# Maxima of the gated product two units at a time, and the residual add split between VectorE and GpSimd

**Profile.** How to read it: one execution, slowest core, us unless ns; L and a number is a source line. 1 busy time by engine, 2 the same in 40 slices (tenths; PEclk the granted TensorE clock), 3 DMA queues, 4 the chain that set the end, 5 groups by cost and what they waited for, 6 DMA issues and landing times.

```text
span 1018.3 us, 14915 instructions
## 1 busy us (share of the span) xinstructions
PE 914.5 (90%) x4985; PEld 641.3 (63%) x4990; DVE 686.3 (67%) x1674; ACT 470.5 (46%) x880; POOL 268.4 (26%) x239
## 2 busy tenths in 40 slices
PE   4689999999999999999999999999989977666794
PEld 3466767677777777676767677777756543334352
DVE  3777677766767676767677766767645534888584
ACT  1234453535444444444453535344433135887690
POOL 2212222212131313122222212131312012664087
PEclk9799999999999999999999999999969999999898
DMA  6500000000000000010000000000000000000023
GB/s 177 150 1 18 7 24 1 25 1 24 0 24 0 24 0 24 0 24 13 10 24 0 24 0 24 0 24 0 3 1 1 1 1 1 0 0 1 1 98 118
DMA packets 18140, 22.05 MB, mean 22 GB/s; under 512 B 2765, under 2 KB 14526, under 8 KB 18110
## 3 DMA queue, kind: packets, MB, share of 16 engines
q1 hardware_dynamic: 18110, 21.66, 7.4%
HBM read 16.20 MB, written 5.46 MB: 21 GB/s over the span
## 4 chain that ended last, share of the span: by engine, by line
PE 41%; issue 27%; DVE 12%; POOL 11%; ACT 3%; SPq 2%; DMA 2%; POOLq 0%; DVEq 0%; ACTq 0%
PE bank L732 12%; PE bank L721 11%; PE bank L616 6%; POOL wts L1439 4%; PE bank L759 3%; PE bank L557 2%; POOL arena L1413 2%; DVE arena L1096 2%; DVE arena L1271 1%; POOL wts L1448 1%; POOL arena L1401 1%; PE bank L602 1%; DVE arena L1244 1%; PE bank L661 1%; POOL wts L1441 1%
## 5 line engine op out<-in xcount | busy, mean ns | idle before, releaser
L1401 POOL TENSOR_TENSOR arena<-arena,poolc 128x3 f32<-128x3 f32 (+1 forms) x48 | 38.8, 808 | 487.6 <-DVE arena L1108 487.6
L732 PE MATMUL bank<-wts,arena 128*128 128x256 f32 (+1 forms) x576 | 129.5, 379 | 0.7 <-ACT arena L955 0.7
L616 PE MATMUL bank<-arena,wts 128*128 128x333 f32 x384 | 120.0, 448 | 1.5 <-DVE arena L1174 0.8
L732 PEld LDWEIGHTS bank<-wts,arena 128*128 128x128 f32 (+1 forms) x576 | 100.1, 176 | 24.0 <-issue 1.2
L721 PE MATMUL bank<-arena,wts 128*128 128x333 f32 x384 | 112.9, 450 | 1.2 <-ACT arena L948 0.2
L643 PE MATMUL bank<-wts,arena 128*128 128x256 f32 x384 | 94.2, 389 | 5.2 <-DVE arena L1227 5.2
L721 PEld LDWEIGHTS bank<-arena,wts 128*128 128x128 f32 x384 | 72.2, 191 | 42.1 <-ACT arena L948 9.5
L616 PEld LDWEIGHTS bank<-arena,wts 128*128 128x128 f32 x384 | 71.5, 190 | 30.8 <-DVE arena L1174 1.3
L643 PEld LDWEIGHTS bank<-wts,arena 128*128 128x128 f32 x384 | 70.7, 191 | 29.6 <-DVE arena L1227 11.3
L1259 DVE TENSOR_TENSOR h<-bank,arena 128x256 f32 (+3 forms) x48 | 17.3, 416 | 94.7 <-PE bank L732 94.7
L955 ACT ACTIVATE arena<-bank,b1c 128x333 f32<-128x333 f32 x96 | 51.3, 534 | 39.3 <-PE bank L721 39.3
(11 more groups left out here) (184 smaller groups left out, 1841.2 us busy)
## 6 DMA issues: line engine op xcount, KB each, us to landing
arena<-in_x SPq DMA_DIRECT2D x32, 256.0 KB, 3.5
out<-wts SPq DMA_DIRECT2D x16, 256.0 KB
wts<-in_W SPq DMA_DIRECT2D x2, 768.0 KB, 9.4
arena<-in_txt SPq DMA_DIRECT2D x16, 77.0 KB
out<-wts SPq DMA_DIRECT2D x16, 77.0 KB
arena<-in_w_down SPq DMA_DIRECT2D x1, 704.0 KB, 7.9
arena<-in_w_gate SPq DMA_DIRECT2D x1, 640.0 KB, 7.2
arena<-in_w_up SPq DMA_DIRECT2D x1, 640.0 KB, 6.6
```

The lines of the kernel that those rows point to most:

```text
L616: last = mm(bk[b][:, 0:T], W[:, k, m * P:(m + 1) * P], w.xn[:, k, 0:T], start=(k == 0), stop=(k == KC - 1))
L732: last = mm(bk[2 - t][0:n, 0:D], w.hid[:, k, t0:t0 + n], W2[:, k, :], start=(k == 0), stop=(k == MC - 1), skip_group_check=True)
L1401: g.tensor_tensor(w.rs[:, 0, 0:n], w.pw[:, 0, 0:n], poolc[:, 0:n], ALU.pow).then_inc(sem_r, 1)
```

**Old kernel.**

| what | us |
|---|---|
| median of three runs | 1019.94 (1018.89 to 1020.57) |
| profiled execution | 1020.09, its span 1018.3 |
| a pair in the gated stage, 862.4 to 932.9 | 11.7 to 11.8 |
| last pair of it, 932.9 to 948.8 | 15.9 |
| a pair in the down stage, 974.4 to 1001.2 | 6.6 to 6.8 |
| VectorE maxima L1318, 5 and 6 units | 1.88, 2.23 |
| VectorE clip L1348, L1352; rescale L1360, L1362 | 1.19, 2.08; 0.69, 0.41 |

**Task.**

```python
def _act_fake_quant(x, clip_factor):
    scale = jax.nn.sigmoid(clip_factor) * jnp.max(jnp.abs(x)) / QMAX
    return jnp.clip(_ste_round(x / scale), -QMAX - 1.0, QMAX) * scale
...
xq = _act_fake_quant(x, clip_x[0])                    # x = layernorm(h)
gate = jnp.einsum('bsh,ih->bsi', xq, _weight_fake_quant(w_gate))   # 704 x 256
up = jnp.einsum('bsh,ih->bsi', xq, _weight_fake_quant(w_up))
h = _act_fake_quant(jax.nn.silu(gate) * up, clip_down[0])
return jnp.einsum('bsi,hi->bsh', h, _weight_fake_quant(w_down))    # added to h
```

**Patch.** The maxima (`largest`) go over two units at a time, after units 2, 4, 6, 8 and 10, and over the last unit alone: six instructions for a pair, where there were two. In the down stage VectorE rescales the small third tile first, then the first two, waits until `outbuf` is free, and adds the residual of the third tile itself; GpSimd waits for that (`oh_ready`) and adds the first two.

```diff
-MX_AT = (5, 5)
+NM = (NU + 1) // 2
...
-                    if u == MX_AT[0]:
-                        largest(i, 0, 0, MX_AT[1])
-                largest(i, 1, MX_AT[1], NU)
+                    if u and u % 2 == 0:
+                        largest(i, u // 2 - 1, u - 2, u)
+                largest(i, NM - 1, NU - 1, NU)
...
+                tt(otmp[b][0:TXT, 2, :], bank[1][0:TXT, 0:D], sdrow[0:TXT, :], ALU.mult).then_inc(oe_ready, 1)
                 tt(otmp[b][:, 0:2, :], bank[0][:].rearrange("p (a b) -> p a b", a=2),
-                   sdrow[:].unsqueeze(1).to_broadcast([P, 2, D]), ALU.mult)
-                tt(otmp[b][0:TXT, 2, :], bank[1][0:TXT, 0:D], sdrow[0:TXT, :], ALU.mult).then_inc(ot_ready, 1)
+                   sdrow[:].unsqueeze(1).to_broadcast([P, 2, D]), ALU.mult).then_inc(ot_ready, 1)
+                dve.wait_ge(oe_ready, j + 1)
+                dve.wait_ge(out_done[b], i * 32 + 32)
+                tt(outbuf[b][0:TXT, 2, :], otmp[b][0:TXT, 2, :], h2[0:TXT, j, 2, :], ALU.add).then_inc(oh_ready, 1)
...
-                    pool.wait_ge(ot_ready, j + 5)
+                    pool.wait_ge(oh_ready, j + 1)
                     pool.wait_ge(out_done[b], i * 32 + 32)
-                    g.tensor_tensor(outbuf[b][:, 0:2, :], otmp[b][:, 0:2, :], h2[:, j, 0:2, :], ALU.add)
-                    g.tensor_tensor(outbuf[b][0:TXT, 2, :], otmp[b][0:TXT, 2, :], h2[0:TXT, j, 2, :],
+                    g.tensor_tensor(outbuf[b][:, 0:2, :], otmp[b][:, 0:2, :], h2[:, j, 0:2, :],
                                     ALU.add).then_inc(of_ready, 1)
```

More of the change, by code:

```diff
@@ L124, in fusion_layer @@
         zmax = sb("zmax", [P, B])
-        hmax = sb("hmax", [P, PAIRS * 2])
+        hmax = sb("hmax", [P, PAIRS * NM])
         hid_n = PAIRS * NU * T
@@ L355, in fusion_layer @@
         of_ready = sem("of_ready")
+        oe_ready = sem("oe_ready")
+        oh_ready = sem("oh_ready")
         amax_ready = sem("amax_ready")
@@ L1317, in largest @@
                 dve.wait_ge(hidn_ready, i * NU + b + 2)
-                v.tensor_reduce(hmax[:, bass.ds(i * 2 + half, 1)], hidden[:, i, a:b, :].rearrange("p u t -> p (u t)"),
+                v.tensor_reduce(hmax[:, bass.ds(i * NM + half, 1)], hidden[:, i, a:b, :].rearrange("p u t -> p (u t)"),
                                 AX.X, ALU.max, apply_absolute_value=True).then_inc(hmax_ready, 1)
@@ L1333, in _ @@
             pair_loop(dve, gated)
-            dve.wait_ge(hmax_ready, PAIRS * 2)
+            dve.wait_ge(hmax_ready, PAIRS * NM)
             v.tensor_reduce(sc[:, 0:1], hmax[:], AX.X, ALU.max).then_inc(zmax_ready, 1)
```

**Predicted.** The prediction took GpSimd's loop to bound seven gated pairs, VectorE the last pair and, after the change, the down stage. Savings of 1.3 + 1.5 + 1.3 = 4.1 us gave 1015.8 us, range 1013.2 to 1018.4.

**Outcome.** Faster: a run takes 0.71% less time than it did.

| what | before | after |
|---|---|---|
| median, us | 1020.14 (1018.89 to 1020.57, 4 runs) | 1012.65 (1011.65 to 1013.94, 4 runs) |
| ratio | | 0.9929, 95% interval 0.9912 to 0.9946 |
| profiled execution, us | 1020.09, span 1018.3 | 1011.65, span 1009.9 |

Both traces fall into the same stages; the marks are the start of GpSimd's first rounding and clipping and the end of its last in the gated stage, the start of the reduction that makes the scale (L1337 before, L1339 after), and GpSimd's first and last add of the down stage.

The account below looks back on a forecast made before the run.

Parts of the forecast that it names:

- 1.3 us for the end of the gated stage: Gated stage's last pair, bound by VectorE: 11.7 us in place of 13.0, a gain of 1.3 us.
- 1.5 us for five periods of the down stage: Down stage: with the small add on VectorE, about 0.3 us saved in each of five periods, 1.5 us.
- The gated stage's loop stays at 11.75 us a pair: Gated stage, seven of eight pairs: they turn on GpSimd's loop without VectorE's maxima, so splitting those moves nothing.
- the leftover: Gated stage's end: the seventh pair's leftover shrinks from 2.23 to 1.31 us.
- The pauses: Gated stage's eighth pair: long maxima cause pauses, which its 10.4 us with small maxima leave out.
- 11 x 0.52 + 5 x 0.83 + 0.48 = 10.4 us: Gated stage's eighth pair: its cost, with 0.83 us for a maximum of two units and 0.48 for one.
- VectorE limits the down stage at 6.3 to 6.45 us a pair: Down stage: VectorE becomes the limit with clip 3.4, twice 1.05 of rescale and 0.4 of add; before, 6.7 us.
- the way by which the time was to end slower: Down stage: store landings hold back VectorE's next clip, period some 7.2 us, time 1021.5 us; slower: 0.05.
- 1.3 at the end: Down stage's end: one or two small adds, 0.73 us each, leave the last stores' path, about 1.3 us.

**Why the direction was right and the size too small.**

The main cause of the 7.5 us is two savings, one behind the last clip of the gated stage and one in the down stage, 2.5 and 3.4 us by the traces. With the split add alone the kernel took 1017.41 us and the down stage, from GpSimd's first add to its last, 46.6 us in place of 50.0; with the small maxima alone it took 1016.67 us and the stretch from GpSimd's last clip to the scale 13.9 us in place of 16.4. The kernel before took 1020.02 us beside them. The forecast named both places. Two terms of its sum failed: 1.3 us for the end of the gated stage, which measured 2.5, and 1.5 us for five periods of the down stage, which measured 2.7. A further 2.1 us of the difference between the two profiles lie ahead of anything that the change touches.

**The gated stage's loop stays at 11.75 us a pair.** Right: GpSimd's work for seven pairs took 77.95 us after and 77.99 before, with GpSimd's 4.29 us wait for ScalarE unchanged. Faster maxima there only change which engine waits.

**The gated stage's end saves 1.3 us.** Half of what it was: 2.5 us. The place was right, a VectorE-bound last pair, and so was the leftover (the seventh pair's last maxima, still to do when the eighth pair begins), which fell from 2.23 to 1.24 us, with 1.31 forecast. The pauses were also real. Before, in the last pair, VectorE had idle time twice and got products later than it could take them:

```profile
939.86 1.70 DVE L1325 SCALAR_TENSOR_TENSOR arena<-bank,c,wts 128x333 f32<-128x333 f32 x3 [0.47 <-ACT wts L1000]
...
945.23 1.26 DVE L1325 SCALAR_TENSOR_TENSOR arena<-bank,c,wts 128x333 f32<-128x333 f32 x2 [0.47 <-ACT wts L1000]
```

After, it had no idle time, and three products took 1.50 us, two 1.03. Start to start, the leftover gave 1.0 us (2.15 to 1.16) and the last pair 1.4 (10.89 to 9.48). The term that failed is "11 x 0.52 + 5 x 0.83 + 0.48 = 10.4 us" for the last pair's work, which measured 9.48: it takes the maxima at full durations and the products at 0.52 us. In the trace three products in a row occupy VectorE for 1.41 us, 0.47 each, and a maximum of two units 0.75, because each instruction begins some 0.08 us before its predecessor is done. So 11 x 0.05 + 5 x 0.08 = 0.95 us account for the 0.9 us of the term. With the leftover the sum had 11.7 us and the trace 10.64. The Trainium skill, "Vector Engine (DVE) Microarchitecture Reference", section 5.2 on measured stream behaviour, puts a built-in operation at 1.0417 ns a column and about 75 ns an instruction after queue overlap. An estimate from that is 0.77 us for a maximum of 666 columns, and the trace's 0.75 agrees; for a product of 333 columns it is 0.42 us, and the trace has 0.47.

**VectorE limits the down stage at 6.3 to 6.45 us a pair.** The limit was right, and so was the total: 6.35 to 6.38 us, with no idle time on VectorE. That the total fits so well is partly luck, since its parts miss both ways: start to start the two small adds take 1.22 us where the sum had 0.8, the rescales 1.86 where it had 2.1, and the clip 3.30 where it had 3.4. With the third tile's residual left out altogether, and the wait for the store kept, the pair fell to 5.71 us. So VectorE's work and not the landing of the stores is the limit, and the way by which the time was to end slower, VectorE held up by each store in turn until a pair takes 7.2 us, did not come about: VectorE waited for stores in the last pair alone.

**The down stage saves 1.5 us in five periods and 1.3 at the end.** It saved 3.4 in all. From GpSimd's second first-of-a-pair add to its seventh, five periods, the time went from 34.55 to 31.82 us, 2.7 saved. The step that failed took every period before as 6.7 us: they ran from 6.4 to 7.6, the last of them with a 1.71 us wait for a store. The first and the last of the five, GpSimd's first add of a pair, before:

```profile
972.03 1.27 POOL L1447 TENSOR_TENSOR wts<-wts,h 128x512 f32<-128x512 f32 x1 [0.77 <-DVE wts L1362]
...
978.43 2.91 POOL L1447 TENSOR_TENSOR wts<-wts,h 128x512 f32<-128x512 f32 x1 [0.77 <-DVE wts L1362]
...
998.98 2.50 POOL L1447 TENSOR_TENSOR wts<-wts,h 128x512 f32<-128x512 f32 x1 [0.84 <-DMA out<-wts]
...
1006.58 1.27 POOL L1447 TENSOR_TENSOR wts<-wts,h 128x512 f32<-128x512 f32 x1 [1.71 <-DMA out<-wts]
```

Behind the seventh the last add came 1.0 us closer, where 1.3 was forecast, and the first period lost 0.3 us.

**What was not in the sum.** The filler matmuls between the scale and the down stage got a higher granted clock, and scale to first add shrank by 0.4 us. And the profiled execution was 2.1 us faster before it reached any changed instruction. That is not shown to come from the change: over six kernels whose code there is the same, this part took 852.3 to 856.4 us. The granted clock goes with it: from 760 to 800 us it is 1.00, 0.98, 0.97, 0.96, 0.95 and 0.94 in the six traces, in the order of rising time. The views of busy time of 720 to 760 and 760 to 800 us, of the kernel before and of the changed one:

```profile
720.00:760.00 40.00, 35.75 (x167) 24.01 (x166) 22.07 (x71) 15.26 (x31) 7.04 (x8) 0.79 0.01 3
760.00:800.00 40.00, 36.39 (x179) 25.43 (x178) 22.57 (x63) 13.16 (x26) 6.05 (x4) 0.96 0.00 1
```

```profile
720.00:760.00 40.00, 35.36 (x170) 23.96 (x169) 22.48 (x71) 15.10 (x30) 7.58 (x9) 0.83 0.01 3
760.00:800.00 40.00, 36.19 (x188) 25.11 (x188) 22.94 (x64) 13.38 (x26) 6.05 (x4) 1.00 0.00 1
```

The columns are window, us, busy us of PE, PEld, DVE, ACT and POOL, granted clock, DMA share, GB/s. So 6.3 of the profile's 8.4 us lie behind this part. The two changes alone add up to 6.0 us by the medians. The whole's 7.5 us has a 95% interval of 5.5 to 9.0, so what it has beyond 6.0 is not shown to be more than spread: 19 runs of the kernel before, taken beside the experiments, lie 6.0 us apart. Why the clock differs there from run to run stays open.

**What to carry to other kernels.**

Where an engine is bound and its instructions are short, add up start-to-start times of instructions that follow each other in the trace, not durations: 0.08 us for each maximum and 0.05 for each product made 0.95 us of error here, in a term of 10.4. Split a reduction that sits between products when the products' buffers feed TensorE: short pieces cost a little more work, start to start 4.2 in place of 3.9 us for a pair, and saved the pauses. One long maximum, over nine units right behind the tenth product, stopped TensorE for 2.9 us; the granted clock of the loop fell from 1.00 to 0.80, and the kernel took 1032.73 us, 12.7 more than before. When work moves from an engine with a chain of waits to one that has spare time, the gain ends where the second is full, so count that engine's pair first.

**What the runs showed of the hardware.**

In the down stage of the changed kernel some instructions of VectorE and GpSimd take turns, and the duration in a row then holds the wait. GpSimd's add of two tiles took 1.26 us while VectorE was idle (at 1013.27 in the kernel before) and 2.07 beside VectorE's first clip instruction: it started at 969.08, that clip ended at 970.02, and the add ended 1.13 us later. VectorE's second clip instruction, started at 970.13, took 2.09 us in place of the 1.21 that it takes while GpSimd is idle, and ended 1.07 us after the add. The small add on VectorE took 0.41 us alone and 0.96 beside GpSimd's. So, by the differences of durations, 0.88 + 0.55 = 1.43 of VectorE's 6.37 us a pair are waits for GpSimd. Not every pair of instructions does this: VectorE's rescale out of a bank ran beside GpSimd's add from 967.35, and both kept their usual length, 0.67 and 1.27 us. In the kernel before, GpSimd's small add took 1.5 us beside the second clip instruction and 0.73 alone; how much of the down stage's gain comes from that no run shows by itself. The Trainium skill, "SBUF — State Buffer", section "Who interferes with whom", says that a VectorE instruction in a two-port mode and a GpSimd instruction contend for a shared pair of ports: whichever issues first has it for the whole instruction, and the other blocks fully. By the same section a VectorE instruction with two SBUF inputs contends with a GpSimd instruction that reads SBUF. The end times above agree with taking turns; that the clip instructions ran in a two-port mode no row shows.
